# Loading the broadcast constants of a GRU-and-attention kernel from GpSimd in the first block instead of from SyncE in the last

## The chip, the cores and the metric

The kernel runs on one core of a Trainium2 chip. Its engines are TensorE (PE in the rows; PEld is its weight load), VectorE (DVE), ScalarE (ACT), GpSimd (POOL) and SyncE (SP). SP only issues transfers here. The metric is the device time of one execution in microseconds (us), as the median of several runs.

## The reference, cut to what matters

Two layers, each added to its input. `x` is 32 sequences x 64 steps x 512 features, all in 32-bit floats.

```python
def cell(h, x):                       # layer 0: a GRU over the 64 steps
    gi = x @ W_ih + b_ih
    gh = h @ W_hh + b_hh
    r = sigmoid(i_r + h_r); z = sigmoid(i_z + h_z)
    n = tanh(i_n + r * h_n)
    return (1.0 - z) * n + z * h
x = x + gru(x, h0=cond)
# layer 1: the 64 steps are summed in 8 blocks; a softmax over the blocks
keys = block_repr @ Wk.T
keys = keys / rms(keys) * rms_weight
attn = softmax(keys . cond[1])        # over 8 blocks
proj = (attn . block_repr) @ Wo.T     # one row per sequence
x = x + layernorm(x + proj) * ln_gamma + ln_beta
```

## The kernel before

**Layout.** 128 partitions hold 4 feature chunks x 32 sequences, so a state is one 128x128 tile. The 64 steps run one after the other in 8 blocks of S = 8 steps; four steps are a quad. The first block (`peeled` or `first`) and the last one (`last=True`) are written out, the six between them are a hardware loop. Steps of a block are numbered from 0 below.

**One step.** PE multiplies the turned state `h_t` with `w_hh` (L618, 32 matmuls, "the gates"). ACT takes the sigmoid (L475), DVE and ACT make the new state between them (L839, L841, L844, L845, L747, L754), and DVE turns it in three parts (L760), of which the first lets PE begin the next step. After its gates PE computes the input product `gi` for the step five ahead (L581, 12 matmuls of 128x384). DVE adds the bias `b_in` to that product and keeps it in `gi_tok` (`keep_gi`, L738), SP moves it into `gi` (L240), and ACT seeds the gates' bank from there (L444) in the step before it is needed. Four such moves fill a quad, and the fourth is waited for first.

**Beside the steps.** After every quad DVE adds the residual (L768) and reduces it (L773, L778, L784), and POOL adds `beta` (`quad_work`, L366). In the last block PE also makes the block keys (`keys`, L595), ACT squares them (`square_keys`, L451), and DVE takes their product with `wq` (`keys_dot`, L802). `wq` and `wq_rec` are `rms_weight` times the query row, in two layouts; DVE forms them with two multiplications (L888, L889) at the end of step 4 of the last block, after waiting for `consts_in`.

**The start.** SP loads `w_ih`, then `w_hh`, each in four pieces of 768 KB, waiting for an earlier piece before each further one. Then it waits for `w_hh_in[2]` and issues two broadcast loads of 768 KB, `b_ih` into `b_in` and `b_hh` into scratch in `cx_all` (L309 and L311). POOL waits for both and adds the reset and update parts of `b_hh` to `b_in` in four operations of 128x256 (L380); DVE waits for the first of them in step 0 and for one more in each of steps 0 to 2. Then POOL loads `beta`.

**Order.** Every engine has one queue, in the order in which its code is written; semaphores join them. A wait holds all that stands behind it on its engine.

Of the kernel before, what the change touches and what calls it, by code (L numbers as in the profile page):

```python
# [33 lines left out]
P = 128  # L34
NJ = D // P
# [11 lines left out]
def gru_block_attention(nc, x_rec_d, x_t_d, cond_d, w_ih_d, w_hh_d, b_ih_d, b_hh_d, rms_d, wk_t_d, wo_t_d, gamma_d,  # L47
# [5 lines left out]
    with ctx:  # L53
# [80 lines left out]
        b_hh_all = cx_all[:, 5 * NJ:8 * NJ, :].rearrange("p t u -> p (t u)")  # L134
# [17 lines left out]
        b_in_loaded, beta_in = sem("b_in_loaded"), sem("beta_in")  # L152
# [76 lines left out]
        def _(sp):  # L229
# [24 lines left out]
            def load_consts():  # L254
                sp.dma_start(q_row.rearrange("p (j u) -> p j u", j=NJ),
                             cond_d.rearrange("(j b) u -> b j u", j=NJ)[1:2].broadcast_to([P, NJ, P])
                             ).then_inc(consts_in, 16)
                sp.dma_start(wq[:], rms_d[None, :].broadcast_to([P, D])).then_inc(consts_in, 16)
                for tile, chunks in ((wq_rec[:], rms_d.rearrange("(j u) -> j u", j=NJ)),
                                     (q_row_rec, cond_d.rearrange("(j b) u -> j b u", j=NJ)[:, 1, :]),  # L260
                                     (gamma[:], gamma_d.rearrange("(j u) -> j u", j=NJ))):
                    sp.dma_start(tile, chunks[:, None, :].broadcast_to([NJ, B, P])).then_inc(consts_in, 16)

            def steps(i, first=False, last=False):
                for s in range(S):
# [13 lines left out]
                    if last and s == 2:  # L279
                        load_consts()  # L280
# [5 lines left out]
            def load_w_hh(k):  # L286
# [47 lines left out]
        def _(pool):  # L334
# [43 lines left out]
            for j in range(NJ):  # L378
                rz_cols = b_in[:, j * G3 + P:(j + 1) * G3]
                pool.tensor_tensor(rz_cols, rz_cols, b_hh_all[:, j * G3:j * G3 + 2 * P], ALU.add  # L380
                                   ).then_inc(b_in_ready, 1)
            pool.dma_start(beta[:], beta_d.rearrange("(j u) -> j u", j=NJ)[:, None, :].broadcast_to([NJ, B, P])
                           ).then_inc(beta_in, 16)
            pool.wait_ge(beta_in, 16)
# [24 lines left out]
        def _(act):  # L409
# [61 lines left out]
            def step(i, s, last=False):  # L471
# [628 lines left out]
```

## Time and profile before

| | us |
|---|---|
| median of 3 runs | 402.97 |
| the three runs | 402.37, 402.97, 404.12 |
| the profiled execution | 404.12 |
| its span | 402.3 |
| PE busy | 359.9 (89%) |
| DVE busy | 287.7 (72%) |
| ACT busy | 136.0 (34%) |
| POOL busy | 59.5 (15%) |

The profiled execution is the slowest of the three; 1.8 us of it lie around the span. Times in the rows count from the start of the span. A row of the timeline gives start, duration, engine, line, operation, the tile written and the tiles read, and the shape; "xN" stands for N instructions merged into one row, and the bracket tells how long the engine idled before it and what ended that.

### The profile page before, as it was taken

Reading aid. Unit: us, or ns where it says so; the run is one execution under the profiler, and the core shown is the slowest. Engines: PE = TensorE matmul, PEld = TensorE weight load, DVE = VectorE, ACT = ScalarE, POOL = GpSimd, SP = SyncE. Lnnn points to the kernel's source line nnn. Section 1 sums busy time; section 2 is a strip of 40 time slices with the busy share of each in tenths; the row PEclk is TensorE's granted clock in tenths of the full one; section 3 lists DMA queues with packets and bytes.
Section 4 is the critical chain, followed back from the end, with each engine's and each line's share of the span. In section 5 each row is a group of like instructions: output and inputs, shape, how many; then the busy total and the mean of one; then the engine's idle time right before and its main releaser. Section 6 shows DMA issues by size and latency. Waiting matters only on the chain.

```text
span 402.3 us, 9322 instructions
## 1 busy us (share of the span) xinstructions
PE 359.9 (89%) x3102; PEld 212.6 (53%) x3102; DVE 287.7 (72%) x1192; ACT 136.0 (34%) x494; POOL 59.5 (15%) x69
## 2 busy tenths in 40 slices
PE   7999999999999999999999999999999997856300
PEld 4545656565656565656565656565656532623100
DVE  2626767776777677767776777677767667799997
ACT  4502232323232323232323232323234543446532
POOL 3012101010101010101010101010101010263563
PEclk9999999999999999999999999999999999896955
DMA  6956525222222222222222222222221230000234
GB/s 231 399 215 134 174 64 170 66 69 65 66 63 67 62 66 63 67 62 66 63 67 62 66 63 67 63 65 63 67 63 42 65 93 26 2 0 1 104 157 156
DMA packets 18368, 35.46 MB, mean 88 GB/s; under 512 B 1940, under 2 KB 10652, under 8 KB 18348
## 3 DMA queue, kind: packets, MB, share of 16 engines
q1 hardware_dynamic: 18268, 35.15, 29.3%
q8 instruction: 10, 0.16, 0.2%
q0 software_dynamic: 80, 0.07, 0.1%
q14 instruction: 10, 0.08, 0.1%
HBM read 19.21 MB, written 4.19 MB: 58 GB/s over the span
## 4 chain that ended last, share of the span: by engine, by line
PE 73%; DVE 15%; DMA 8%; SPq 1%; issue 1%; POOL 1%; ACT 0%; DVEq 0%; POOLq 0%
PE gates_ps L618 38%; PE gi_ps L581 32%; DVE cx_all L1009 5%; DMA xb_all<-in_w_ih_dram 3%; DVE cx_all L1030 2%; DMA w_hh<-in_w_hh_dram 2%; DMA gamma<-in_gamma_dram 2%; DMA cx_all<-in_b_hh_dram 1%; DVE cx_all L1058 1%; PE third_ps L682 1%; PE third_ps L618 1%; DVE w_hh L1001 1%; PE fourth_ps L618 1%; DVE w_hh L995 1%; DVE cx_all L1025 1%
## 5 line engine op out<-in xcount | busy, mean ns | idle before, releaser
L618 PE MATMUL gates_ps<-w_hh,h_t 128*32 128x384 f32 x1920 | 167.3, 489 | 2.4 <-DVE h_t L760 2.1
L618 PEld LDWEIGHTS gates_ps<-w_hh,h_t 128*32 128x32 f32 x1920 | 56.7, 109 | 84.5 <-issue 54.4
L581 PE MATMUL gi_ps<-w_ih_hi,xt_hi 128*128 128x384 f32 x240 | 86.8, 362 | 0.0
L475 ACT ACTIVATE rz<-gates_ps 128x256 f32<-128x256 f32 x60 | 23.0, 384 | 171.3 <-PE gates_ps L618 171.3
L581 PE MATMUL gi_ps<-w_ih_lo,xt_hi 128*128 128x384 f32 x240 | 80.9, 337 | 0.0
L581 PE MATMUL gi_ps<-w_ih_hi,xt_lo 128*128 128x384 f32 x240 | 80.7, 336 | 0.0
L839 DVE TENSOR_TENSOR rz<-gates_ps,rz 128x128 f32<-128x128 f32 x60 | 17.5, 292 | 80.2 <-ACT rz L475 80.2
L581 PEld LDWEIGHTS gi_ps<-w_ih_hi,xt_hi 128*128 128x128 f32 x240 | 45.0, 188 | 37.5 <-issue 36.8
L366 POOL TENSOR_TENSOR xb_all<-x,beta 128x512 f32 (+1 forms) x16 | 21.2, 1322 | 175.9 <-DVE x L768 175.9
L581 PEld LDWEIGHTS gi_ps<-w_ih_lo,xt_hi 128*128 128x128 f32 x240 | 45.1, 188 | 0.0
L581 PEld LDWEIGHTS gi_ps<-w_ih_hi,xt_lo 128*128 128x128 f32 x240 | 45.1, 188 | 0.0
L760 DVE STREAM_TRANSPOSE h_t<-hist 128x32 f32<-128x32 f32 x189 | 36.5, 217 | 2.4 <-issue 0.2
L754 DVE TENSOR_TENSOR hist<-zh,n 128x32 f32<-128x32 f32 (+1 forms) x192 | 34.2, 201 | 2.2
L738 DVE TENSOR_TENSOR gi_tok<-gi_ps,b_in 128x384 f32<-128x384 f32 x60 | 33.1, 551 | 2.0 <-POOL b_in L380 1.5
L747 DVE SCALAR_TENSOR_TENSOR n<-rz,n 128x32 f32<-128x32 f32 (+1 forms) x192 | 31.0, 189 | 0.0
L484 ACT ACTIVATE n<-n 128x32 f32<-128x32 f32 (+1 forms) x128 | 28.9, 256 | 3.8 <-DVE n L844 3.8
L435 ACT ACTIVATE gates_ps<-bhh_n 128x128 f32<-128x128 f32 x60 | 16.9, 281 | 21.5 <-DVE rz L839 21.5
L444 ACT ACTIVATE gates_ps<-gi 128x256 f32<-128x256 f32 x60 | 22.5, 375 | 1.9 <-DMA gi<-gi_tok 0.3
L844 DVE TENSOR_TENSOR n<-rz,gi 128x32 f32<-128x32 f32 x120 | 21.6, 222 | 0.0
L406 POOL TENSOR_TENSOR cx_all<-cx_all,xb_all 128x1024 f32<-128x1024 f32 x7 | 17.5, 2501 | 16.4 <-DVE cx_all L1009 15.4
L372 POOL COPY br_all<-br_cur 128x128 f32 x7 | 2.0, 289 | 100.0 <-DVE br_turned L792 100.0
L784 DVE TENSOR_REDUCE bs<-x 128x128 f32<-128x512 f32 x15 | 16.1, 1074 | 0.0
(197 smaller groups left out, 332.7 us busy)
## 6 DMA issues: line engine op xcount, KB each, us to landing
gi<-gi_tok SPq DMA_DIRECT2D x60, 192.0 KB, 3.3
x<-in_x_rec_dram SPq DMA_DIRECT2D x16, 256.0 KB, 2.8
x_t<-in_x_t_dram SPq DMA_DIRECT2D x15, 256.0 KB, 3.2
out_dram<-cx_all SPq DMA_DIRECT2D x7, 512.0 KB, 2.6
xb_all<-in_w_ih_dram SPq DMA_DIRECT2D x4, 768.0 KB, 6.9
w_hh<-in_w_hh_dram SPq DMA_DIRECT2D x4, 768.0 KB, 7.9
wo_t<-in_wo_t_dram SPq DMA_DIRECT2D x1, 1024.0 KB, 5.4
wk_t<-in_wk_t_dram SPq DMA_DIRECT2D x1, 1024.0 KB, 5.5
```

What stands on the lines that cost most here:

```text
L366: pool.tensor_tensor(xb_all[:, bass.ds(quad * Q, Q), :], x1[:], over_steps(beta), ALU.add).then_inc(xb_ready, 1)
L444: act.activation(gates_ps[:, P:3 * P], gi[:, (s // Q) % 2, first + P:first + G3], ACT.Copy).then_inc(seeded, 1)
L475: act.activation(rz[:], gates_bank(t)[:, P:3 * P], ACT.Sigmoid).then_inc(rz_ready, 1)
L484: act.activation(n[:, c], n[:, c], ACT.Tanh).then_inc(n_ready, 1)
L581: mm = pe.matmul(gi_ps[tok][:, 0:G3], a[:, k, :], w[:, k, gi_cols(j)], start=(k == 0 and a is xt_hi and w is w_ih_hi), stop=(k == NJ - 1 a ...
L618: mm = pe.matmul(gates_bank(t)[j * B:(j + 1) * B, P:], h_t[:, k * B:(k + 1) * B], chunk(w_hh, k, j), start=False, stop=(k == NJ - 1), skip ...
L738: dve.tensor_tensor(gi_tok[:, tok, :], gi_ps[tok][:, 0:G3], b_in[:, gi_cols(j)], ALU.add).then_inc(gi_tok_ready, 1)
L747: dve.scalar_tensor_tensor(out=n[:, c], in0=z[:, c], scalar=1.0, in1=n[:, c], op0=ALU.subtract, op1=ALU.mult).then_inc(terms_ready, 1)
L754: dve.tensor_tensor(hist[:, s, c], zh[:, c], n[:, c], ALU.subtract).then_inc(h_ready, 1)
L760: dve.transpose(h_t[:, c], hist[:, s, c]).then_inc(ht_ready, 1)
L844: dve.tensor_tensor(n[:, c], r[:, c], i_n[:, c], ALU.add).then_inc(n_pre_ready[number], 1)
L1009: ins = dve.scalar_tensor_tensor(out=cx_all[:, c * C + t, :], in0=u_of(c, t), scalar=rstd[:, c * C + t:c * C + t + 1], in1=gamma[:], op0=A ...
```

## The change

- **Bias loads.** They wait for the second piece of `w_hh` in place of the third. Of `b_hh` only the reset and update columns are loaded, four runs of 1 KB per partition, 512 KB in place of 768 KB.
- **Bias sum.** POOL adds all four parts in one operation of 128x1024. DVE's further waits on it in steps 0 to 2 are gone, since the first covers all.
- **Constants.** The five loads that SP issued in step 2 of the last block, and `beta`, are issued by POOL right after the bias sum. POOL waits for all six before its first `quad_work`.
- **Products.** The two multiplications that form `wq` and `wq_rec` are in step 6 of the first block, with the wait for all six loads. ACT and `keys_dot` no longer wait for `wq_ready`.
- **`keys_dot(0)`** stands at the end of step 4 of the last block instead of step 5.

```diff
-            sp.wait_ge(w_hh_in[2], 16)
+            sp.wait_ge(w_hh_in[1], 16)
             sp.dma_start(b_in[:], b_ih_d.rearrange("j n -> (j n)")[None, :].broadcast_to([P, 3 * D])
                          ).then_inc(b_in_loaded, 16)
-            sp.dma_start(b_hh_all, b_hh_d.rearrange("j n -> (j n)")[None, :].broadcast_to([P, 3 * D])
-                         ).then_inc(b_in_loaded, 16)
+            sp.dma_start(b_hh_rz, b_hh_d[None, :, 0:2 * P].broadcast_to([P, NJ, 2 * P])).then_inc(b_in_loaded, 16)
...
             pool.wait_ge(b_in_loaded, 32)
-            for j in range(NJ):
-                rz_cols = b_in[:, j * G3 + P:(j + 1) * G3]
-                pool.tensor_tensor(rz_cols, rz_cols, b_hh_all[:, j * G3:j * G3 + 2 * P], ALU.add
-                                   ).then_inc(b_in_ready, 1)
-            pool.dma_start(beta[:], beta_d.rearrange("(j u) -> j u", j=NJ)[:, None, :].broadcast_to([NJ, B, P])
-                           ).then_inc(beta_in, 16)
-            pool.wait_ge(beta_in, 16)
+            rz_cols = b_in[:].rearrange("p (j n) -> p j n", j=NJ)[:, :, P:]
+            pool.tensor_tensor(rz_cols, rz_cols, b_hh_rz, ALU.add).then_inc(b_in_ready, 1)
+            pool.wait_ge(w_hh_in[NJ - 1], 16)
+            for tile, chunks in ((gamma[:], gamma_d.rearrange("(j u) -> j u", j=NJ)),
+                                 (beta[:], beta_d.rearrange("(j u) -> j u", j=NJ)),
+                                 (wq_rec[:], rms_d.rearrange("(j u) -> j u", j=NJ)),
+                                 (q_row_rec, cond_d.rearrange("(j b) u -> j b u", j=NJ)[:, 1, :])):
+                pool.dma_start(tile, chunks[:, None, :].broadcast_to([NJ, B, P])).then_inc(consts_in, 16)
+            pool.dma_start(q_row.rearrange("p (j u) -> p j u", j=NJ),
+                           cond_d.rearrange("(j b) u -> b j u", j=NJ)[1:2].broadcast_to([P, NJ, P])
+                           ).then_inc(consts_in, 16)
+            pool.dma_start(wq[:], rms_d[None, :].broadcast_to([P, D])).then_inc(consts_in, 16)
+            pool.wait_ge(consts_in, 16 * 6)
             quad_work(0)
...
                 if last and s in (4, 6):
-                    if s == 4:
-                        act.wait_ge(wq_ready, 2)
                     square_keys(s // 2 - 2)
...
                 if last and s == 4:
-                    dve.wait_ge(consts_in, 16 * 5)
-                    dve.tensor_tensor(wq[:], wq[:], q_row, ALU.mult).then_inc(wq_ready, 1)
-                    dve.tensor_tensor(wq_rec[:], wq_rec[:], q_row_rec, ALU.mult).then_inc(wq_ready, 1)
-                if last and s == 5:
                     keys_dot(0)
...
             for s in range(S):
                 step(0, s, peeled=True)
+                if s == 6:
+                    dve.wait_ge(consts_in, 16 * 6)
+                    dve.tensor_tensor(wq[:], wq[:], q_row, ALU.mult).then_inc(wq_ready, 1)
+                    dve.tensor_tensor(wq_rec[:], wq_rec[:], q_row_rec, ALU.mult).then_inc(wq_ready, 1)
```

`load_consts` and its call on SP are removed, and so are DVE's waits for `wq_ready` in `keys_dot` and for `b_in_ready` in steps 0 to 2.

VectorE, the end of step 4 of the last block and the begin of step 5, in the kernel before; the first two rows turn the last parts of the state, L778 centres a quad, L888 and L889 form the query weights, L839 opens step 5:

```order
L760 STREAM_TRANSPOSE h_t<-hist 128x32 [waits h_ready]
L760 STREAM_TRANSPOSE h_t<-hist 128x64 [waits h_ready]
L778 SCALAR_TENSOR_TENSOR cx_all<-small_ps,x 128x512 [waits mean_ready]
L888 TENSOR_TENSOR wq<-wq,keys_sq 128x512 [waits consts_in]
L889 TENSOR_TENSOR wq_rec<-wq_rec,keys_wq 128x128
L839 TENSOR_TENSOR rz<-gates_ps,rz 128x128 [waits rz_ready]
L841 TENSOR_TENSOR zh<-rz,hist 128x32
```

The two multiplications stand between the quad's centring and the next step. The same place in the changed kernel (L769 is what L778 was, L792 is `keys_dot`, L829 is L839):

```order
L751 STREAM_TRANSPOSE h_t<-hist 128x32 [waits h_ready]
L751 STREAM_TRANSPOSE h_t<-hist 128x64 [waits h_ready]
L769 SCALAR_TENSOR_TENSOR cx_all<-small_ps,x 128x512 [waits mean_ready]
L792 ISA keys_wq,key_dot<-gi_ps,wq 128x512 [waits key_sq_ready]
L792 ISA key_dot 128x1
L829 TENSOR_TENSOR rz<-gates_ps,rz 128x128 [waits rz_ready]
L831 TENSOR_TENSOR zh<-rz,hist 128x32
```

The multiplications and the wait for the loads have left, and the dot product of the keys has come from step 5. GpSimd after its set-up, in the kernel before; L380 is the bias sum, L366 the first `quad_work`:

```order
L380 TENSOR_TENSOR b_in<-b_in,cx_all 128x256 [waits b_in_loaded,made]
L380 TENSOR_TENSOR b_in<-b_in,cx_all 128x256 x3
L382 DMA beta<-in_beta_dram 128x1x128
L366 TENSOR_TENSOR xb_all<-x,beta 128x512 [waits x1_ready,beta_in]
```

And in the changed kernel (L366 is now the bias sum, L353 the `quad_work`; `keys_wq` and `keys_sq` are the tiles that the query row passes through):

```order
L366 TENSOR_TENSOR b_in<-b_in,cx_all 128x4x256 [waits b_in_loaded,made]
L372 DMA gamma<-in_gamma_dram 128x1x128 [waits w_hh_in3]
L372 DMA beta<-in_beta_dram 128x1x128
L372 DMA wq_rec<-in_rms_weight_dram 128x1x128
L372 DMA keys_wq<-in_cond_dram 128x1x128
L373 DMA keys_sq<-in_cond_dram 128x4x128
L376 DMA wq<-in_rms_weight_dram 128x512
L353 TENSOR_TENSOR xb_all<-x1,beta 128x512 [waits x1_ready,consts_in]
```

Four sums have become one, and one load has become six, all ahead of the first `quad_work`.

## Rows read from the trace of the kernel before

**Rows 1.** The page, shares of the chain that ended last, by engine.

```profile
PE 73%; DVE 15%; DMA 8%; SPq 1%; issue 1%; POOL 1%; ACT 0%; DVEq 0%; POOLq 0%
```

**Rows 2.** Timeline of the last block, steps 4 to 6: TensorE.

```profile
324.55 2.79 PE L618 MATMUL gates_ps<-w_hh,h_t 128*32 128x384 f32 x32 [0.19 <-ACT gates_ps L444]
327.26 1.98 PE L595 MATMUL gi_ps<-wk_t,br_t 128*128 128x512 f32 x4
...
329.44 2.79 PE L618 MATMUL gates_ps<-w_hh,h_t 128*32 128x384 f32 x32
...
336.05 2.79 PE L618 MATMUL gates_ps<-w_hh,h_t 128*32 128x384 f32 x32 [1.94 <-DVE h_t L760]
```

**Rows 3.** Timeline, same stretch: ScalarE and VectorE.

```profile
327.40 0.38 ACT L475 ACTIVATE rz<-gates_ps 128x256 f32<-128x256 f32 x1 [1.65 <-PE gates_ps L618]
...
329.97 0.65 DVE L778 SCALAR_TENSOR_TENSOR cx_all<-small_ps,x 128x512 f32<-128x512 f32 x1
...
332.51 0.69 DVE L888 TENSOR_TENSOR wq<-wq,keys_sq 128x512 f32<-128x512 f32 x1 [1.90 <-DMA gamma<-in_gamma_dram]
...
333.44 0.60 ACT L451 ACTIVATE keys_sq<-gi_ps 128x512 f32<-128x512 f32 x1 [4.35 <-DVE wq_rec L889]
...
334.03 0.38 ACT L475 ACTIVATE rz<-gates_ps 128x256 f32<-128x256 f32 x1
...
337.54 0.68 DVE L802 CUSTOM_DVE_ANT_0 keys_wq<-gi_ps,wq 128x512 f32<-128x512 f32 x1
```

**Rows 4.** One window of the start; last columns: clock, DMA share, GB/s.

```profile
22.00:23.00 1.00, 0.98 (x16) 0.19 (x8) 0.00 (x0) 0.00 (x0) 0.00 (x0) 1.00 0.10 43
```

**Rows 5.** Chain that ended last, in the start: start, us, what.

```profile
22.39 0.33 SPq L309
22.77 5.68 DMA cx_all<-in_b_hh_dram
...
35.36 2.31 PE gi_ps L581 x12
```

**Rows 6.** Timeline of the start, steps 0 to 2, all engines.

```profile
24.29 0.85 PE L618 MATMUL first_ps<-w_hh,h_t 128*32 128x384 f32 x8 [0.93 <-DMA w_hh<-in_w_hh_dram]
...
27.22 0.34 DVE L754 TENSOR_TENSOR hist<-zh,n 128x32 f32<-128x32 f32 x2
27.36 2.79 PE L618 MATMUL keys_ps<-w_hh,h_t 128*32 128x384 f32 x32
28.59 2.82 POOL L380 TENSOR_TENSOR b_in<-b_in,cx_all 128x256 f32<-128x256 f32 x4 [22.89 <-DMA cx_all<-in_b_hh_dram]
29.36 1.25 DVE L738 TENSOR_TENSOR gi_tok<-gi_ps,b_in 128x384 f32<-128x384 f32 x2 [1.52 <-POOL b_in L380]
...
30.07 0.44 PE L581 MATMUL gi_ps<-w_ih_hi,xt_hi 128*128 128x384 f32 x1
...
32.57 2.79 PE L618 MATMUL third_ps<-w_hh,h_t 128*32 128x384 f32 x32
```

**Rows 7.** Groups by line of GpSimd, shapes apart: busy us, mean ns of one.

```profile
L406 POOL TENSOR_TENSOR cx_all<-cx_all,xb_all 128x1024 f32<-128x1024 f32 x7 | 17.5, 2501 | 16.4 <-DVE cx_all L1009 15.4 <-DVE cx_all L1025 0.9
```

**Rows 8.** Timeline of the tail: GpSimd and VectorE.

```profile
384.44 5.18 POOL L406 TENSOR_TENSOR cx_all<-cx_all,xb_all 128x1024 f32<-128x1024 f32 x2 [2.12 <-DVE cx_all L1009]
...
387.34 2.31 DVE L995 TENSOR_TENSOR w_hh<-w_hh 128x16 f32<-128x16 f32 x1
```

**Rows 9.** DMA issues from 21, 29, 33 and 50 us on: KB, us to landing.

```profile
b_in<-in_b_ih_dram SPq DMA_DIRECT2D x1, 768.0 KB, 3.8
...
beta<-in_beta_dram POOLq DMA_DIRECT2D x1, 64.0 KB, 6.7
...
gi<-gi_tok SPq DMA_DIRECT2D x1, 192.0 KB, 5.1
...
gi<-gi_tok SPq DMA_DIRECT2D x10, 192.0 KB, 3.3
```

**Rows 10.** Timeline of the first block, begin of step 7: VectorE.

```profile
61.02 0.29 DVE L839 TENSOR_TENSOR rz<-gates_ps,rz 128x128 f32<-128x128 f32 x1 [1.74 <-ACT rz L475]
```

More of the change, by code:

```diff
@@ L133, in gru_block_attention @@
         own_rows = cx_all[:, 3 * NJ + 1, :]
-        b_hh_all = cx_all[:, 5 * NJ:8 * NJ, :].rearrange("p t u -> p (t u)")
+        b_hh_rz = cx_all[:, 5 * NJ:7 * NJ, :].rearrange("p (j c) u -> p j (c u)", j=NJ)
         zeros = cx_all[:, 3 * NJ, :]
@@ L151, in gru_block_attention @@
         warmed, bias_laid, bias_kept = sem("warmed"), sem("bias_laid"), sem("bias_kept")
-        b_in_loaded, beta_in = sem("b_in_loaded"), sem("beta_in")
+        b_in_loaded = sem("b_in_loaded")
         first_seeded, pe_warmed, zeros_made = sem("first_seeded"), sem("pe_warmed"), sem("zeros_made")
@@ L252, in load_residual @@
                 sp.dma_start(x1[:], x_rec_d[:, bass.ds(quad * Q, Q), :]).then_inc(x_res_ready, 16)
[L254 to L262, printed above, removed]
             def steps(i, first=False, last=False):
@@ L278, in steps @@
                         move_gi(i, s)
-                    if last and s == 2:
-                        load_consts()
             def load_w_ih(k):
@@ L796, in keys_dot @@
                 rows = slice(0, (4 - group) * B)
-                dve.wait_ge(wq_ready, 2)
                 dve.wait_ge(key_sq_ready, group + 1)
@@ L866, in step @@
                     keep_gi(Q, Q)
-                if peeled and s < Q - 1:
-                    dve.wait_ge(b_in_ready, s + 2)
                 if not (last and t + 5 >= T):
```

## The prediction, made before the changed kernel ran

> **What bounds the kernel now.** I read the chain of waits first. TensorE carries 73% of it [rows 1], and through the loop the chain is a plain alternation of gates (2.7 us) and input product (2.3 us). In a full step TensorE never waits, so nothing that VectorE, GpSimd or the transfers save there moves the end. A change like this can pay only where TensorE stands still: in the start, in the steps of the last block that have no input product, and in the tail. The timeline shows two such places that the change touches. The reader should look at the idle brackets on TensorE and ask, for each, what ended it.
>
> **Place one, the last block.** The gates of step 5 start at 329.44, those of step 6 not before 336.05, with TensorE idle for 1.94 us ahead of them [rows 2]. The steps on both sides take 4.9 us (324.55 to 329.44). What is late is ScalarE. It should have read the gates of step 5 right after they were done, as it did one step earlier: 327.40 less 324.55 is 2.85 us after the begin of the gates, so at 329.44 + 2.85 = 332.29. It started at 334.03 [rows 3]. In between it stood 4.35 us in front of `square_keys`, waiting for the products of VectorE, which themselves waited for the last of five loads until 332.51 [rows 3].
>
> In the changed kernel nothing of that is left: the loads are 290 us old, and ScalarE needs only the keys, which TensorE has made by 327.26 + 1.98 = 329.24 [rows 2]. Gain: 334.03 - 332.29 = **1.74 us**. What is late next? `keys_dot(0)` moves into this step. It can start when the quad's centring ends (329.97 + 0.65 = 330.62) and takes about 0.8 us (0.68 and its accumulator read) [rows 3]. It ends at 331.4, while VectorE's next step starts behind ScalarE's 332.29 + 0.4. So it is covered by the gates of step 5, with 1.3 us to spare, and the full 1.74 stands. In step 5, where it was before, it leaves a hole on VectorE that nobody waits for. The five issues taken from SP cost nothing there and save nothing: the next item on SP waits for step 5 anyway.
>
> **Place two, the start.** Here the change speeds up a load and lengthens what follows it. Before, `b_in` was issued at 22.39 and landed 3.8 us later, at 26.2; `b_hh` was issued at 22.77 and landed 5.68 us later, at 28.45 [rows 5, 9]. GpSimd began its sum at 28.59 and VectorE took the first quarter at 29.36 after waiting 1.52 us; TensorE's next product followed at 30.07, which is 0.71 us behind [rows 6].
>
> When does the sum start now? The issue moves from the third to the second piece of `w_hh`, some 1.9 us earlier (the third landed at 22.39, the fourth at 24.29 [rows 5, 6], and I take the same distance for the second). But an earlier issue is not an earlier landing. Between 22 and 23 us the DMA engines were only 10% busy [rows 4], and yet the fourth piece landed at 24.29: one or two engines were far behind the rest, and a load is complete only when the last engine is done. For those the queue had no hole: 24.29, then 26.2 for `b_in`, 1.9 us for each 768 KB. So they gain only by the smaller size, a third of the 2.25 us between 26.2 and 28.45, that is 0.75 us, and the sum would start at 28.59 - 0.75 = 27.85. The ends: if the laggards follow the issue after all, 28.59 - 1.9 - 0.75 = 25.9; if runs of 1 KB give back what the size saves, 28.6 as before. I take 28.0, near the first working, since the landings of the pieces bear it out.
>
> How long is the sum? It is one operation of 128x1024. The tail's operations of that shape took 2.50 us on average [rows 7]; four separate ones took 2.82 [rows 6]. I take 2.5. Then `b_in` is ready at 30.5, where its first quarter was ready at 29.3 before. VectorE starts at 30.57, 1.21 us later than before, and TensorE's product at 31.28; with 2.31 us [rows 5] it ends at 33.59, where the gates of step 2 started at 32.57 before [rows 6]. Cost: **1.02 us**. The state of step 1 would be there by 33.4, so it is the product that is late. One operation in place of four thus saves GpSimd 0.3 us and costs TensorE 1 us, because only the first quarter was urgent. The cost is the start of the sum less 26.98: 0.5 for a start at 27.5, 1.6 for 28.6, up to 0.4 more if the sum takes the 2.9 of four.
>
> **The rest of the change.** The two multiplications (0.69 and, from the gap to the next row, some 0.3 us) go into step 6 of the first block. VectorE was idle for 1.74 us before step 7 [rows 10], so they fit with 0.7 us to spare, if the loads are there. The waits on `b_in_ready` in steps 0 to 2 were met. GpSimd's wait for the fourth piece of `w_hh` is met too. Its six loads are issued from 30.5 on; queued behind them on GpSimd is the first `quad_work`, wanted at some 45 us.
>
> **Sum.** -1.74 + 1.02 = -0.72 us. The profiled execution should go from a span of 402.3 to 401.6 us. It was 1.15 us above the median of the three; I take the difference over to the median: 402.97 - 0.72 = **402.3 us**. About 0.5%, or 2 us, is what a measurement of this kernel can tell from no change, and this is below it. With the bounds of the start alone: 401.7 to 402.9.
>
> **Rival 1, the sum blocks the state.** In the tail a multiplication of 16 columns on VectorE, with both inputs in SBUF, took 2.31 us, and ended when GpSimd's sum of 128x1024 did (384.44 + 5.18 = 389.62) [rows 8]. So VectorE and GpSimd exclude each other for such pairs, for the whole operation. The Trainium skill, SBUF — State Buffer, section "Who interferes with whom", says the same: a VectorE instruction with two SBUF inputs waits until a GpSimd one that reads SBUF has finished, and the one that comes first wins. By that rule, the trace agrees, an earlier load is worse than a later one here. The last such operations of step 0 run at 27.22 to 27.56 [rows 6]. If the sum starts before some 27.4, one of them waits until it ends, and TensorE gets the state some 2.3 us late, less the 0.2 us that the wait for the bias costs now: 2.1 us in place of 1.02. Result: -1.74 + 2.1 = +0.4, 403.3 us. For it: the early issue. Against it: the laggards, which put the start at 27.85. The margin is half a microsecond. Chance 0.15.
>
> **Rival 2, the loads hold up the moves of the product.** One state-input move took 5.1 us while `beta` was in flight, against 3.3 in the loop [rows 9]. The fourth move of a quad has no slack to speak of: the gates at 324.55 waited 0.19 us for the seeding behind one [rows 2]. Now six loads are in flight where one was, from 31 to perhaps 43 us, and the fourth move of the quad is issued at some 39.5. Price up to 1.8 us, I take 1.2: 403.5 us. The skill's page DMA: Bandwidth & Descriptors, section "Issuing engines are not separate DMA queues", states that transfers of all issuing engines share the same 16 DMA engines and interleave, so that issuing them from GpSimd would shield nobody. Chance 0.18.
>
> **Rival 3, the loads come too late.** `beta` took 6.7 us from issue to landing [rows 9]. If the six ran one behind the other, the last would land at 30.5 + 6 x 6.7 = 70.7. It decides from 61.1 on (61.02 shifted by 1.0, less the 0.9 of the multiplications). VectorE would stand in step 6 for 9.6 us with TensorE behind it: -0.72 + 9.6, 411.8 us, slower. For it: I have only one load of this kind to look at. Against it: `beta` held GpSimd far shorter than it took to land. Chance 0.04.
>
> **Rival 4, the start costs nothing,** because the sum starts at 27.5 or is shorter than 2.5: near -1.6, 401.3 us. Chance 0.11.
>
> **How the numbers follow.** The forecast has 0.52, the rivals 0.15, 0.18, 0.04 and 0.11. The likeliest case gives 402.3 us. The range goes from 401.2, which takes in most of rival 4, to 403.9, which takes in rivals 1 and 2. Faster by over 0.5% needs more than 2.0 us; only rival 4 with a tail that falls well comes near it: 0.11. Slower by over 0.5% is rival 3 and the worst of rivals 1 and 2 together: 0.07. Within 0.5%: 0.82.
>
> **What would show it.** In the last block: gates of steps 5 and 6 about 4.9 us apart, no idle time of ScalarE before `square_keys` beyond the keys', `keys_dot(0)` over before the next sigmoid. In the start: the sum's start time (27.4 parts forecast and rival 1), its length, VectorE's wait for it, and whether an operation with two SBUF inputs in step 0 is stretched. Then the landing time of the fourth move of the quad near 40 us, and VectorE's wait for the loads in step 6, which should be none. I am wrong if the start costs under 0.3 or over 2 us, or if the last block gives back less than 1.5.

## The result: 6.6 us slower, and where they went

| | before | changed |
|---|---|---|
| median, us (4 runs each) | 402.67 | 409.23 |
| the runs, us | 401.77 to 404.12 | 408.44 to 409.87 |
| ratio with 95% interval | 1 | 1.016 [1.0134, 1.0184] |
| span of the profiled execution | 402.3 | 407.0 |
| PE busy | 359.9 (89%) | 361.7 (89%) |

The two profiled spans differ by 4.7 us, the medians by 6.6, since the profiled execution of before (404.12 us) lay above its median and that of the changed kernel (408.77 us) below its own. I account for the 4.7. The shares of the chain hardly moved against [rows 1], but one entry is new in the page's list by line, a wait for the input product's move (4% of 407 us, 16 us):

```profile
PE 72%; DVE 15%; DMA 9%; SPq 1%; issue 1%; POOL 1%; ACT 0%; DVEq 0%; ACTq 0%; POOLq 0%
PE gates_ps L609 40%; PE gi_ps L572 31%; DVE cx_all L998 5%; DMA gi<-gi_tok 4%; DVE cx_all L1019 2%; DMA xb_all<-in_w_ih_dram 2%; DMA w_hh<-in_w_hh_dram 2%; DMA cx_all<-in_b_hh_dram 2%; DVE cx_all L1047 1%; DVE w_hh L990 1%; DVE w_hh L965 1%; DVE w_hh L984 1%; POOL b_in L366 1%; DVE cx_all L1014 1%; PE gi_ps L586 0%
```

To place the loss I took the start of the gates of each of the 64 steps from TensorE's timeline, in both traces, and compared the distances:

| stretch (starts of the gates) | before | changed | difference |
|---|---|---|---|
| span's start to step 1 | 27.36 | 26.30 | -1.06 |
| step 1 to 2 | 5.21 | 5.68 | +0.47 |
| step 3 to 4 | 5.01 | 11.32 | **+6.31** |
| step 4 to 5 | 5.12 | 7.71 | **+2.59** |
| last block, step 5 to 6 | 6.61 | 4.88 | **-1.73** |
| all other steps together | 291.63 | 291.29 | -0.34 |
| last gates to the span's end | 61.36 | 59.82 | -1.54 |
| sum | 402.3 | 407.0 | +4.7 |

The gates of steps 3 and 4 in the kernel before, 5.01 us apart:

```profile
37.60 2.79 PE L618 MATMUL fourth_ps<-w_hh,h_t 128*32 128x384 f32 x32
42.61 2.79 PE L618 MATMUL gates_ps<-w_hh,h_t 128*32 128x384 f32 x32
```

The 1.06 us at the beginning are not the change's: experiment 5, whose start is that of the kernel before, has 26.06. The forecast gain in the last block is there, and it is buried under 8.9 us in the first block. Timeline of the changed kernel, steps 3 and 4 of the first block (columns as in [rows 6]; L729 is `keep_gi`, L240 the move of the product, L258 the load of `wo_t`, L437 ScalarE's seeding, L609 the gates):

```profile
38.86 0.56 DVE L729 TENSOR_TENSOR gi_tok<-gi_ps,b_in 128x384 f32<-128x384 f32 x1 [1.39 <-DMA gi<-gi_tok]
...
39.45 0.55 SPq L240 DMA_DIRECT2D gi<-gi_tok  x1
...
40.04 0.97 SPq L258 DMA_DIRECT2D wo_t<-in_wo_t_dram  x1
...
45.89 0.56 DVE L729 TENSOR_TENSOR gi_tok<-gi_ps,b_in 128x384 f32<-128x384 f32 x1 [3.42 <-DMA gi<-gi_tok]
...
47.85 0.39 ACT L437 ACTIVATE gates_ps<-gi 128x256 f32<-128x256 f32 x1 [6.61 <-DMA gi<-gi_tok]
...
48.30 1.51 PE L609 MATMUL gates_ps<-w_hh,h_t 128*32 128x384 f32 x8 [5.86 <-ACT gates_ps L437]
```

The fourth move of the quad was issued at 39.45. ScalarE, which waits for it, went on at 47.85, 8.4 us after the issue, where a move takes 3.3 [rows 9]. TensorE, with its product of step 3 done, stood 5.86 us behind ScalarE. The view of the moves' own line in the changed kernel gives the slowest and who waited:

```profile
who waited for it (us, times):
  DVE gi_tok L729: 7.2, 3
  ACT gates_ps L437: 6.9, 2
...
DMA to landing us min/median/max: 3.3/3.3/10.6
```

A move took 3.3 us in the median and 10.6 at worst. What else was in flight were GpSimd's six loads, issued from 29.00 to 33.3. The two large ones, from the DMA issues between 29 and 60 us of the same kernel (KB, us to landing):

```profile
keys_sq<-in_cond_dram POOLq DMA_DIRECT2D x1, 256.0 KB, 11.1
wq<-in_rms_weight_dram POOLq DMA_DIRECT2D x1, 256.0 KB, 12.2
```

Issued at 31.91 and 32.70, they landed near 43.0 and 44.9. The third move landed only after that, at 45.8, and the fourth at 47.8. The other transfers of SP were late as well: `wo_t` (1024 KB, issued at 40.04) took 11.0 us instead of 5.4.

The second part of the loss, 2.59 us, has another place. The gates of step 4 took 5.35 us instead of 2.79. Windows of the changed kernel (stretch, its length, busy us of PE, PEld, DVE, ACT and POOL, then clock, DMA share and GB/s):

```profile
38.00:40.00 2.00, 1.76 (x24) 0.49 (x16) 1.14 (x2) 0.17 (x1) 0.00 (x0) 1.00 0.98 33
40.00:42.00 2.00, 1.92 (x11) 1.93 (x12) 1.71 (x13) 0.88 (x4) 0.00 (x0) 1.00 0.87 33
46.00:47.00 1.00, 0.00 (x0) 0.00 (x0) 0.45 (x2) 0.00 (x0) 0.00 (x0) 0.93 1.03 237
47.00:48.00 1.00, 0.00 (x0) 0.00 (x0) 0.97 (x2) 0.15 (x1) 0.16 (x1) 0.50 1.03 367
49.00:51.00 2.00, 2.00 (x20) 0.67 (x16) 0.00 (x0) 0.00 (x0) 0.11 (x1) 0.50 1.06 226
```

Read the clock column: TensorE did nothing from 42.4 on, the granted clock fell from 1.00 (2.4 GHz) to 0.50 (1.2 GHz) near 47, and stayed there until 53, so nearly all of the gates of step 4 ran at half speed. Read the last two columns in the first two rows as well: the DMA engines count as busy (0.98 and 0.87) while 33 GB/s arrive. In the kernel before, the same two stretches show a share of 0.25 at 73 GB/s and of 0.76 at 197 GB/s. The share is not a share of occupation in the strict sense: it passes 1 in three of the rows, so the times of packets on one engine overlap in it.

**The start.** Rows of the changed kernel that answer [rows 6] (L366 is the bias sum, L745 the new state, L572 the product):

```profile
26.17 0.34 DVE L745 TENSOR_TENSOR hist<-zh,n 128x32 f32<-128x32 f32 x2
26.30 0.16 PEld L609 LDWEIGHTS keys_ps<-w_hh,h_t 128*32 128x32 f32 x8 [0.25 <-DVE h_t L751]
...
26.68 2.37 POOL L366 TENSOR_TENSOR b_in<-b_in,cx_all 128x1024 f32<-128x1024 f32 x1 [20.97 <-DMA cx_all<-in_b_hh_dram]
...
29.08 1.02 DVE L729 TENSOR_TENSOR gi_tok<-gi_ps,b_in 128x384 f32<-128x384 f32 x2 [2.29 <-POOL b_in L366]
...
29.70 0.44 PE L572 MATMUL gi_ps<-w_ih_hi,xt_hi 128*128 128x384 f32 x1 [0.61 <-DVE gi_tok L729]
```

The sum began at 26.68 and took 2.37 us. The last operation of VectorE with two SBUF inputs in step 0 ended at 26.51, 0.17 us before it. VectorE waited 2.29 us for the sum, and TensorE's product followed 0.62 us behind VectorE. The step from 1 to 2 became 0.47 us longer, but all of it lies earlier than before.

**The last block.** Rows that answer [rows 2, 3] (L444 is `square_keys`, L792 `keys_dot`, L468 the sigmoid):

```profile
337.26 0.60 ACT L444 ACTIVATE keys_sq<-gi_ps 128x512 f32<-128x512 f32 x1 [0.20 <-PE gi_ps L586]
...
337.41 2.79 PE L609 MATMUL gates_ps<-w_hh,h_t 128*32 128x384 f32 x32
...
338.51 0.67 DVE L792 CUSTOM_DVE_ANT_0 keys_wq<-gi_ps,wq 128x512 f32<-128x512 f32 x1
...
340.25 0.38 ACT L468 ACTIVATE rz<-gates_ps 128x256 f32<-128x256 f32 x1 [2.30 <-PE gates_ps L609]
...
342.29 2.79 PE L609 MATMUL gates_ps<-w_hh,h_t 128*32 128x384 f32 x32 [0.21 <-DVE h_t L751]
```

The gates are 4.88 us apart, ScalarE no longer waits for VectorE but 0.20 us for the keys, and `keys_dot` is over at 339.2, 1 us before the sigmoid ends its wait.

### The profile page after: what moved, and what is told of

Same layout as the page of the kernel before. It is cut to its first block, busy times and chain, and to the rows that moved or that the text cites. A ratio compares the mean times of both kernels' runs of the same rounds, so it can differ in the third digit from the quotient of the medians.

```text
span 407.0 us, 9316 instructions
## 1 busy us (share of the span) xinstructions
PE 361.7 (89%) x3102; PEld 211.4 (52%) x3102; DVE 287.0 (71%) x1192; ACT 136.1 (33%) x494; POOL 62.4 (15%) x71
## 4 chain that ended last, share of the span: by engine, by line
PE 72%; DVE 15%; DMA 9%; SPq 1%; issue 1%; POOL 1%; ACT 0%; DVEq 0%; ACTq 0%; POOLq 0%
PE gates_ps L609 40%; PE gi_ps L572 31%; DVE cx_all L998 5%; DMA gi<-gi_tok 4%; DVE cx_all L1019 2%; DMA xb_all<-in_w_ih_dram 2%; DMA w_hh<-in_w_hh_dram 2%; DMA cx_all<-in_b_hh_dram 2%; DVE cx_all L1047 1%; DVE w_hh L990 1%; DVE w_hh L965 1%; DVE w_hh L984 1%; POOL b_in L366 1%; DVE cx_all L1014 1%; PE gi_ps L586 0%
## 5 line engine op out<-in xcount | busy, mean ns | idle before, releaser
L609 PE MATMUL gates_ps<-w_hh,h_t 128*32 128x384 f32 x1920 | 169.8, 495 | 6.5 <-ACT gates_ps L437 5.9
L609 PEld LDWEIGHTS gates_ps<-w_hh,h_t 128*32 128x32 f32 x1920 | 57.2, 110 | 90.3 <-issue 52.7
L572 PE MATMUL gi_ps<-w_ih_hi,xt_hi 128*128 128x384 f32 x240 | 86.9, 362 | 0.9 <-DVE gi_tok L729 0.6
L468 ACT ACTIVATE rz<-gates_ps 128x256 f32<-128x256 f32 x60 | 23.1, 385 | 175.7 <-PE gates_ps L609 175.7
L572 PE MATMUL gi_ps<-w_ih_hi,xt_lo 128*128 128x384 f32 x240 | 80.6, 336 | 0.0
L572 PE MATMUL gi_ps<-w_ih_lo,xt_hi 128*128 128x384 f32 x240 | 80.4, 335 | 0.0
L829 DVE TENSOR_TENSOR rz<-gates_ps,rz 128x128 f32<-128x128 f32 x60 | 17.5, 291 | 84.9 <-ACT rz L468 84.9
L572 PEld LDWEIGHTS gi_ps<-w_ih_hi,xt_hi 128*128 128x128 f32 x240 | 45.0, 187 | 39.1 <-issue 36.8
L353 POOL TENSOR_TENSOR xb_all<-x,beta 128x512 f32 (+1 forms) x16 | 21.2, 1324 | 182.9 <-DVE x L759 182.9
L572 PEld LDWEIGHTS gi_ps<-w_ih_lo,xt_hi 128*128 128x128 f32 x240 | 45.1, 188 | 0.0
L572 PEld LDWEIGHTS gi_ps<-w_ih_hi,xt_lo 128*128 128x128 f32 x240 | 45.1, 188 | 0.0
L729 DVE TENSOR_TENSOR gi_tok<-gi_ps,b_in 128x384 f32<-128x384 f32 x60 | 33.1, 553 | 9.5 <-DMA gi<-gi_tok 7.2
L745 DVE TENSOR_TENSOR hist<-zh,n 128x32 f32<-128x32 f32 (+1 forms) x192 | 34.3, 201 | 2.2
L437 ACT ACTIVATE gates_ps<-gi 128x256 f32<-128x256 f32 x60 | 22.5, 375 | 8.5 <-DMA gi<-gi_tok 6.9
L835 DVE TENSOR_TENSOR zh<-rz,hist 128x96 f32<-128x96 f32 x64 | 16.1, 252 | 0.0
```

The costliest lines, as they stand in the source:

```text
L353: pool.tensor_tensor(xb_all[:, bass.ds(quad * Q, Q), :], x1[:], over_steps(beta), ALU.add).then_inc(xb_ready, 1)
L437: act.activation(gates_ps[:, P:3 * P], gi[:, (s // Q) % 2, first + P:first + G3], ACT.Copy).then_inc(seeded, 1)
L468: act.activation(rz[:], gates_bank(t)[:, P:3 * P], ACT.Sigmoid).then_inc(rz_ready, 1)
L572: mm = pe.matmul(gi_ps[tok][:, 0:G3], a[:, k, :], w[:, k, gi_cols(j)], start=(k == 0 and a is xt_hi and w is w_ih_hi), stop=(k == NJ - 1 a ...
L609: mm = pe.matmul(gates_bank(t)[j * B:(j + 1) * B, P:], h_t[:, k * B:(k + 1) * B], chunk(w_hh, k, j), start=False, stop=(k == NJ - 1), skip ...
L729: dve.tensor_tensor(gi_tok[:, tok, :], gi_ps[tok][:, 0:G3], b_in[:, gi_cols(j)], ALU.add).then_inc(gi_tok_ready, 1)
```

## The experiments

Theory T: the early loads hold up the moves of the product on the DMA engines, and the low clock behind the stall adds to it. The rivals were GpSimd's own queue as the cause, the sum or its loads as the cause, and the position of the loads in time. All times are medians; each ratio is to the kernel before on the same chip, with its 95% interval. The ratio differs by up to 0.15% from the quotient of the two medians, so a difference of under 0.6 us between medians says nothing here. In the first batch before had 403.32 us (19 runs), in the second 403.01 (13), in the third 402.91 (23).

**1. The loads behind the first quad's work (from the changed kernel).** `beta` is still loaded first, the other five follow `quad_work(0)`; the multiplications move to step 0 of the last block.

```diff
+            pool.dma_start(beta[:], ...).then_inc(beta_in, 16)
+            pool.wait_ge(beta_in, 16)
+            quad_work(0)
             for tile, chunks in ((gamma[:], ...), (wq_rec[:], ...), (q_row_rec, ...)):
...
-            pool.wait_ge(consts_in, 16 * 6)
-            quad_work(0)
```

> The changed kernel with five of GpSimd's six loads issued after its first quad_work instead of ahead of it (beta stays ahead), and the two multiplications in step 0 of the last block. Theory A, the loads hold up the moves of the input product of the first quad: the 6.3 us between steps 3 and 4 and the 2.6 us of slow gates in step 4 go, and the time is near 409.2 - 8.9 = 400.3 us; the moves issued at 30 to 40 us land in 5 us or less. Theory B, the early bias load and the single long sum are what costs: the time stays above 407 us, since that part is unchanged.

Measured: 402.93 us, 1.0006 [0.9978, 1.0033]. The stall of steps 3 to 5 is gone (5.14 and 5.13), and a smaller one has come with the loads: step 7 to 8 takes 6.94 us. The move issued at 48.17 landed after 11.5 us. Timeline of this kernel:

```profile
59.74 0.56 DVE L730 TENSOR_TENSOR gi_tok<-gi_ps,b_in 128x384 f32<-128x384 f32 x1 [1.91 <-DMA gi<-gi_tok]
...
64.28 2.79 PE L610 MATMUL gates_ps<-w_hh,h_t 128*32 128x384 f32 x32 [0.97 <-ACT gates_ps L438]
```

The delay travels with the loads, which are issued from 44.96 to 48.4 here. VectorE waited 1.91 us for the late move and TensorE lost 1.9 us instead of 6.3, about what the last block gives back.

**2. The bias part alone (from the kernel before).**

```diff
-            sp.wait_ge(w_hh_in[2], 16)
+            sp.wait_ge(w_hh_in[1], 16)
...
+            sp.dma_start(b_hh_rz, b_hh_d[None, :, 0:2 * P].broadcast_to([P, NJ, 2 * P])).then_inc(b_in_loaded, 16)
...
+            pool.tensor_tensor(rz_cols, rz_cols, b_hh_rz, ALU.add).then_inc(b_in_ready, 1)
```

> The kernel before with the bias part of the change alone: load after the second piece of w_hh, 512 KB, one sum. Beta and the constants as before. Theory A: within 1 us of the kernel before, 402 to 403.7 us; the step from the gates of step 1 to those of step 2 takes about 5.7 us instead of 5.2, and the fourth piece of w_hh does not land later. Theory B: 406 us or more.

Measured: 403.63 us, 0.9999 [0.9964, 1.0035]. No difference, so the 6.6 us don't come from here. Step 1 to 2 takes 5.65 us, as in the changed kernel.

**3. The loads on SP, right behind the fourth move (from the kernel before).** `load_consts` stays on SP and is called in step 6 of the first block; the multiplications go to step 0 of the last block, `keys_dot(0)` to its step 4.

```diff
-                    if last and s == 2:
+                    if first and s == 6:
                         load_consts()
```

> The kernel before with the last block's part alone: SP's five constant loads stay on SP and are issued after the fourth move of the second quad in step 6 of the first block, the multiplications are in step 0 of the last block, keys_dot(0) in step 4. If the last block gives back only the wait of ScalarE, 1.74 us: 400.9 us. If removing TensorE's 1.94 us of idle time also keeps the granted clock at its upper level in the tail, where it was at the lower one from 346 to 350 us before: 1.4 us more, 399.5 us. If loads on SP's own queue hold up the moves as those of GpSimd did: above 405 us.

Measured: 408.15 us, 1.0133 [1.0053, 1.0214]. GpSimd issues none of the five here, and the loss is 4.8 us, with a wide interval (4 runs). The stall sits behind the place where the loads now are: SP issues them from 58.38 to 64.1, and steps 10 to 11 and 11 to 12 take 9.34 and 7.89 us. Of the second, 2.6 us are again gates at a granted clock of 0.50 (5.35 us instead of 2.79). Timeline of this kernel, and the issues from 55 to 70 us:

```profile
81.31 1.51 PE L616 MATMUL gates_ps<-w_hh,h_t 128*32 128x384 f32 x8 [4.26 <-DVE h_t L758]
```

```profile
wk_t<-in_wk_t_dram SPq DMA_DIRECT2D x1, 1024.0 KB, 13.6
gi<-gi_tok SPq DMA_DIRECT2D x3, 192.0 KB, 10.5
```

Three moves took 10.5 us in the median, the slowest of this kernel 13.6. So the delay does not need GpSimd's queue. The last block's step 5 to 6 is 4.88 us here too.

**4. TensorE kept busy through the stall (from the changed kernel).** 30 matmuls whose result nobody reads stand behind the product of step 3.

```diff
+                if first and s == 3:
+                    for _ in range(30):
+                        pe.matmul(small_ps[:, 0:G3], xt_hi[:, 0, :], w_ih_hi[:, 0, 0:G3], start=True, stop=True)
```

> The changed kernel with 30 further matmuls of 128x384, of which nothing is read, behind the input product of step 3 of the first block, where TensorE stands idle for 5.9 us. If the 5.35 us of the gates of step 4 (2.79 elsewhere) are the clock at its lower level after the idle time, they take 2.8 us and the time is 409.2 - 2.6 = 406.6 us. If they are slow because of the transfers in flight, nothing changes, 409.2 us. If the extra matmuls run longer than the wait, the step gets up to 1 us later.

Measured: 407.3 us, 1.0106 [1.0041, 1.0171]. Timeline of this kernel and one of its windows:

```profile
42.34 5.37 PE L616 MATMUL small_ps<-w_ih_hi,xt_hi 128*128 128x384 f32 x30
48.25 2.79 PE L609 MATMUL gates_ps<-w_hh,h_t 128*32 128x384 f32 x32 [0.55 <-ACT gates_ps L437]
```

```profile
49.00:51.00 2.00, 2.00 (x29) 0.60 (x21) 0.00 (x0) 0.00 (x0) 0.00 (x0) 1.00 1.05 216
```

The stall stays (step 3 to 4: 11.31 us), the gates behind it take 2.79 us at a granted clock of 1.00, and step 4 to 5 takes 5.13 us instead of 7.71. So in the profiled execution 2.6 us of the loss are the clock after the idle time, and 6.3 are the wait. The medians give back less, 1.9 us (409.23 to 407.3).

**5. The last block's gain without any early load (from the kernel before).** The query row gets a place of its own, so that ScalarE's squares, which overwrite it before, need not wait for the multiplications. These move to step 5, in front of `keys_dot(0)`.

```diff
-        q_row, q_row_rec = keys_sq[:], keys_wq[:, 0:P]
+        q_row = cx_all[:, T - Q:T, :].rearrange("p t u -> p (t u)")
+        q_row_rec = keys_wq[:, 0:P]
...
-                    if s == 4:
-                        act.wait_ge(wq_ready, 2)
...
-                if last and s == 4:
+                if last and s == 5:
                     dve.wait_ge(consts_in, 16 * 5)
```

> The kernel before, with the query row loaded into steps 60 to 63 of cx_all instead of into keys_sq, so that ScalarE's square_keys need not wait for the multiplications, and these moved from step 4 to step 5 of the last block. All loads stay where they were: on SP, in the last block, behind the last move. If ScalarE's wait was the whole cost in the last block, steps 5 to 6 take 4.9 us instead of 6.6, and with the clock kept at its upper level in the tail the time is 3.1 us below the kernel before; without the clock's part 1.7 us below. If the loads, which landed at 332.5 us, come late for step 5 as well, no change.

Measured: 400.4 us, 0.9946 [0.9925, 0.9967]. It beats both kernels. Timeline of this kernel's last block (L452 squares, L617 gates, L887 the multiplication):

```profile
327.38 0.60 ACT L452 ACTIVATE keys_sq<-gi_ps 128x512 f32<-128x512 f32 x1 [0.19 <-PE gi_ps L594]
...
332.41 2.79 PE L617 MATMUL gates_ps<-w_hh,h_t 128*32 128x384 f32 x32 [0.21 <-DVE h_t L759]
333.90 0.67 DVE L887 TENSOR_TENSOR wq<-wq,cx_all 128x512 f32<-128x512 f32 x1
```

The squares start right behind the keys, and the multiplications lie in VectorE's idle time 6.5 us later. ScalarE's wait was what the late loads cost here; moving the loads was not needed. In time the interval allows a gain of 1.3 to 3.0 us, which takes in the 1.73 us of that wait.

**6, 7. Which of the loads (both from the changed kernel).** In 6 GpSimd issues the four loads of 64 KB early, and SP the query row and `rms_weight` into `wq` in step 2 of the last block. In 7 it is the reverse: `beta` and the two of 256 KB are early, the other three late. Multiplications and waits in both are where they were before the change.

```diff
+                    if last and s == 2:
+                        sp.dma_start(q_row.rearrange("p (j u) -> p j u", j=NJ), ...).then_inc(late_in, 16)
+                        sp.dma_start(wq[:], rms_d[None, :].broadcast_to([P, D])).then_inc(late_in, 16)
...
-            pool.wait_ge(consts_in, 16 * 6)
+            pool.wait_ge(consts_in, 16 * 4)
```

> The changed kernel with only the four loads of 64 KB issued by GpSimd in the start; the two of 256 KB (the query row and the norm weights for wq) are issued by SP in the last block, step 2, with the multiplications and the wait in step 4. If the two large loads hold up the moves (the query row alone is 512 runs of 512 bytes): no stall after step 3, near 400.5 us. If the four small ones do, which the kernel before had one of: the stall stays, near 409 us. If it goes by bytes, a third of the stall: near 403 us.

> The reverse: GpSimd issues beta and the two loads of 256 KB in the start, SP the three of 64 KB in the last block. If the large loads hold up the moves: near 409 us, with the fourth move of the first quad landing 7 us or more after its issue. If the small ones do: near 401 us.

Measured: 6 gives 403.0 us, 1.0018 [0.999, 1.0045]; 7 gives 408.63 us, 1.0152 [1.0118, 1.0185]. In 6 step 3 to 4 takes 7.02 us, a stall of 2.0, and the two loads left to SP were in time for the last block, whose steps from 3 on are all 4.9 us; gain and loss cancel. The gates of step 4 in 6:

```profile
44.09 2.79 PE L609 MATMUL gates_ps<-w_hh,h_t 128*32 128x384 f32 x32 [0.85 <-ACT gates_ps L435]
```

In 7 the same step takes 11.99 us, 7.0 more than before, and the step behind it its usual 5.12. Here TensorE stood ahead of the product of step 3:

```profile
46.14 0.69 PE L574 MATMUL gi_ps<-w_ih_hi,xt_hi 128*128 128x384 f32 x1 [5.36 <-DVE xt_lo L723]
```

The product took 3.8 us instead of 2.3, at a granted clock of 0.50 from 47 to 49. So of the 7.0 us some 5.4 are the wait and 1.6 the clock, and they compare with all 8.9 us of the changed kernel. The four small loads cost about what one of them suggested; the two large ones carry most of the loss. The last block has no stall in 7 either, with three small loads left in it (step 5 to 6: 4.88 us).

**8. The loads issued by ScalarE (from the changed kernel),** after its step 0.

```diff
+                if s == 0:
+                    for tile, chunks in ((gamma[:], ...), (beta[:], ...), (wq_rec[:], ...), (q_row_rec, ...)):
+                        act.dma_start(tile, chunks[:, None, :].broadcast_to([NJ, B, P])).then_inc(consts_in, 16)
+                    act.dma_start(q_row.rearrange("p (j u) -> p j u", j=NJ), ...).then_inc(consts_in, 16)
+                    act.dma_start(wq[:], rms_d[None, :].broadcast_to([P, D])).then_inc(consts_in, 16)
```

> The changed kernel with the six loads issued by ScalarE after step 0, at about the same time, instead of by GpSimd. If the loads themselves hold up the moves on the shared DMA engines, the stall stays, near 409 us. If it is GpSimd's software queue that does, it goes, near 400.5 us; ScalarE's six issues may cost up to 1 us in step 1.

Measured: 411.81 us, 1.0233 [1.0207, 1.0259], the slowest of all. Timeline of this kernel:

```profile
43.83 0.56 DVE L729 TENSOR_TENSOR gi_tok<-gi_ps,b_in 128x384 f32<-128x384 f32 x1 [11.66 <-DMA gi<-gi_tok]
...
45.82 4.91 PE L609 MATMUL fourth_ps<-w_hh,h_t 128*32 128x384 f32 x32 [8.85 <-DVE h_t L751]
```

Step 2 to 3 takes 13.92 us. The slowest move took 14.1 us, the longest of all kernels. Two things differ from the changed kernel besides the queue: ScalarE issues the loads from 25.22 to 29.5, 4 us earlier, and SP's issue of an `x_t` load at 30.33 took 4.58 us instead of 0.58, so that the next move was issued at 34.96 instead of 31.02. How much of the longer stall is due to either was not tried. Whoever issues these loads, the moves wait: GpSimd, SP and ScalarE all did it.

**9, 10. Query row or `rms_weight` (both as 7, with one of the two large loads early).** Both load `beta` and then 256 KB from GpSimd at 29.9 us. In 9 that is the query row, four runs of 512 bytes for each partition; in 10 it is `wq`, one run of 2 KB for each.

```diff
-            pool.dma_start(wq[:], rms_d[None, :].broadcast_to([P, D])).then_inc(consts_in, 16)
-            pool.wait_ge(consts_in, 16 * 6)
+            pool.wait_ge(consts_in, 16 * 2)
```

(This is 9. In 10 the query row's load is the one that leaves.)

> The changed kernel with beta and the query row (256 KB in 512 runs of 512 bytes) issued by GpSimd in the start, and everything else, the norm weights for wq (256 KB in 128 runs of 2 KB) among it, by SP in the last block. If the number of short runs is what holds up the moves: nearly the whole stall stays, 407 us or more. If it is the bytes: half of it, near 404 us.

> The same with wq's load in the start and the query row in the last block. Equal in bytes, a quarter of the runs. If the number of short runs counts: no stall beyond what beta and one load cause, 400 to 402 us. If the bytes: near 404 us.

Measured: 9 gives 408.12 us, 1.014 [1.0091, 1.0189]; 10 gives 404.26 us, 1.0037 [1.0013, 1.0061]. Same bytes, same queue, same moment, 3.9 us apart. In the first block alone they are further apart: from the gates of step 2 to those of step 5 it is 22.58 us in 9, 16.74 in 10 and 15.16 in the kernel before. In the last block 9 has 4.89 us from step 5 to 6 and 10 still 6.12, with the query row among its four late loads. The DMA issues from 28 to 31 us, the queue's row for 28 to 50 us (packets, MB, share of 16 engines), and one window, in 9:

```profile
keys_sq<-in_cond_dram POOLq DMA_DIRECT2D x1, 256.0 KB, 11.2
```

```profile
q0 software_dynamic: 160, 0.33, 27.3%
```

```profile
34.00:36.00 2.00, 2.00 (x19) 1.38 (x12) 1.26 (x6) 0.55 (x2) 0.00 (x0) 1.00 0.90 34
```

and in 10:

```profile
wq<-in_rms_weight_dram POOLq DMA_DIRECT2D x1, 256.0 KB, 5.6
```

```profile
q0 software_dynamic: 160, 0.33, 5.9%
```

```profile
34.00:36.00 2.00, 2.00 (x19) 1.38 (x12) 0.00 (x0) 0.38 (x1) 0.00 (x0) 1.00 0.99 147
```

Both queues carry `beta` and one large load in 160 packets. At a like share of busy engines (0.90 and 0.99), 34 GB/s arrive in 9 and 147 in 10. In time of one DMA engine the queue's rows say 0.273 x 16 x 22 = 96 us in 9 and 0.059 x 16 x 22 = 21 us in 10. With `beta` alone, in the kernel before, the same row of the same window is

```profile
q0 software_dynamic: 80, 0.07, 2.4%
```

which is 8 us. So the query row's packets took 88 us of engine time and those of `wq` 12: seven times as long for the same bytes. These prices add up elsewhere. 7 has 30.2% or 106 us (8 + 88 + 12 = 108), 6 has 8.3% or 29 us (four small loads: 32), and the changed kernel

```profile
q0 software_dynamic: 480, 0.79, 36.8%
```

or 130 us (4 x 8 + 88 + 12 = 132). 10 still pays something: step 2 to 3 takes 6.27 us, since VectorE waited 4.02 us for a move.

**11, 12. The version of experiment 5 with the earlier bias loads,** with four sums (11) and with one (12).

```diff
+            sp.wait_ge(w_hh_in[1], 16)
...
             for j in range(NJ):
                 rz_cols = b_in[:, j * G3 + P:(j + 1) * G3]
-                pool.tensor_tensor(rz_cols, rz_cols, b_hh_all[:, j * G3:j * G3 + 2 * P], ALU.add
+                pool.tensor_tensor(rz_cols, rz_cols, b_hh_rz[:, j, :], ALU.add
```

> The version with the query row apart and the multiplications in step 5, with the bias loads early and short as in the changed kernel, but the bias sum in four operations as before. If the earlier load is worth something once the first quarter is ready early, step 1 to 2 takes 5.0 us and the time is 0 to 0.7 us below that version's 400.4. If the laggard DMA engines decide when it lands, the same.

> The same with the one long bias sum of the changed kernel. From the profiles so far step 1 to 2 takes 5.65 us with it against 5.0 to 5.2 with four, so 0.5 to 0.7 us above the run with four sums. If the sum's length does not matter, equal to it.

Measured: 11 gives 400.43 us, 0.995 [0.993, 0.9969]; 12 gives 401.57 us, 0.9971 [0.9949, 0.9993]. The sum and VectorE's wait for it, first in 11:

```profile
26.77 2.81 POOL L380 TENSOR_TENSOR b_in<-b_in,cx_all 128x256 f32<-128x256 f32 x4 [21.06 <-DMA cx_all<-in_b_hh_dram]
...
27.53 1.25 DVE L736 TENSOR_TENSOR gi_tok<-gi_ps,b_in 128x384 f32<-128x384 f32 x2 [0.70 <-POOL b_in L380]
```

then in 12:

```profile
26.88 2.37 POOL L379 TENSOR_TENSOR b_in<-b_in,cx_all 128x1024 f32<-128x1024 f32 x1 [21.17 <-DMA cx_all<-in_b_hh_dram]
...
29.27 1.02 DVE L734 TENSOR_TENSOR gi_tok<-gi_ps,b_in 128x384 f32<-128x384 f32 x2 [2.27 <-POOL b_in L379]
```

One operation is 0.44 us shorter than four and lets VectorE begin 1.74 us later. Step 1 to 2 takes 5.65 us in 12 and 5.00 in 11, and the gates of step 4 start 1.0 us later. The medians differ by 1.1 us in the same sense, though the intervals of the two ratios overlap, so the loss in time is likely and not shown. The earlier and smaller load by itself brings nothing that the runs can tell: the ratios of 11 and 5 are 0.995 and 0.9946.

## Why the prediction was wrong, step by step

- **The last block** (gain 1.74 us): right, measured 1.73, and by the steps given. ScalarE's wait went, `keys_dot(0)` was covered, and nothing else became late in this block.
- **The tail** was not in the sum. It is 1.54 us shorter in the profiled execution. Part of this is the clock: behind the last gates the twelve matmuls of 128x384 took 3.18 us before, where the granted clock was 0.50 from 347 to 350, and 2.34 in the changed kernel (rows below, before first). The hole that was closed may be the reason. The two profiles with the whole hole show a low clock close behind it: before at 347 to 350, experiment 2 at 335 to 339, where the gates of step 6 took 4.38 us. None of the other twelve has a low clock between step 5 of the last block and 12 us behind its last gates. But experiment 10, which keeps a step of 6.12 us there, is among these twelve, and two cases are few. Experiment 5 gains 2.6 us by its medians and 1.3 to 3.0 by its interval, so the runs don't show that more than the 1.73 us of waits comes back on average; whether the clock adds to it stays open.

```profile
345.60 3.18 PE L682 MATMUL third_ps<-w_ih_hi,xt_hi 128*128 128x384 f32 x12
```

```profile
351.85 2.34 PE L673 MATMUL third_ps<-w_ih_hi,xt_hi 128*128 128x384 f32 x12
```

- **The start of the sum** (28.0 us): wrong, it was 26.68, and 26.5 to 26.9 in ten of the eleven kernels that have the early loads (27.67 in experiment 7). "An earlier issue is not an earlier landing" was too strong: the issue moved by 2.95 us and the sum by 1.91. With the old loads it began at 27.1 to 28.6 (experiments 5 and 3, and before), so the gain is smaller than those 1.91 suggest, and the value lies within my ends of 25.9 and 28.6.
- **Its length** (2.5) and the 0.71 us to the product were about right: 2.37, and 29.70 less 29.08 is 0.62. By my own formula, cost = start less 26.98, a start at 26.68 costs nothing, which is what experiment 2 shows for the time. Rival 4 had the start free of cost already at 27.5, where the same formula gives 0.5 us. What the long sum wastes against four short ones showed only in the profiles of 11 and 12, about 1 us.
- **Rival 1** (the sum blocks the state) did not come, by 0.17 us. With my start of 28.0 the margin had looked like half a microsecond and more.
- **"The rest of the change" and rival 2** hold the step that failed. The sum put the effect of the six loads on the moves of the product at nothing, and only rival 2 gave it a price. The multiplications fitted and their loads were there in time, so rival 3 was rightly small. But the six loads were priced by the one row that I had, `beta` with 64 KB and a move of 5.1 us: "price up to 1.8 us, I take 1.2", with a chance of 0.18. That row prices the small loads well (experiment 6: 2.0 us). It says nothing about twelve times the bytes, and nothing about the query row, which alone took eleven times `beta`'s engine time. The trace of before had this load too, in the last block, where no move of the product is issued behind it; I read the five loads there only for when they landed, not for what they occupied. Measured in place of 1.2: 6.3 us of wait.
- **The clock behind the wait** was missing from rival 2 altogether. In the changed kernel the clock fell to 0.50 during the stall, and the gates behind it paid 2.6 us more by experiment 4's profile; in experiment 7 it was 1.6 us, in the product behind the wait. With both, and the start at no cost, the sum is 402.97 - 1.74 + 6.3 + 2.6 = 410.1 us, against 409.23 measured.

By the Trainium skill, DMA: Bandwidth & Descriptors, section "Issuing engines are not separate DMA queues", transfers started from any engine run on the same 16 DMA engines and interleave. The runs agree: experiments 3 and 8 issue the loads from SP and from ScalarE, and lose 1.3% and 2.3%.

## What to carry to other kernels

A load that is moved out of a quiet stretch must be priced where it goes, by the DMA time that it occupies there and by its shape, not by its bytes or its issue; look in the old trace for how long that very load takes and who else is then in flight. Before moving loads, ask what exactly waits for them: here it was ScalarE's reuse of a buffer, and giving the query row a place of its own gained 0.5% with every load left where it was. If only a part of a result is wanted first, it can be worth keeping the operation that makes it in parts (experiments 11 and 12, about 1 us, not beyond the noise). And a stall of TensorE can cost more than its length: look at the granted clock of the work behind it.

## What the runs showed of the hardware

- **Equal bytes, sevenfold time.** A broadcast of 256 KB in four runs of 512 bytes for each partition took 88 us of one DMA engine's time in its packets, one of 2 KB runs 12, both from GpSimd and in 80 packets each. While the first ran, 34 GB/s arrived at a share of 0.90 (experiment 9), against 147 at 0.99 with the second (experiment 10). The runs' count doesn't explain it: the four small loads of experiment 6 are 512 runs of 512 bytes too, and took 29 us. Whether the source's addresses, the same for every partition, or the way the load is cut makes the difference was not tried. Nor is engine time the whole price, and a high share is not the only sign of a crawl: in experiment 8 the queue of ScalarE showed 11.0% of 25 us, 44 us in 1200 packets, and from 32 to 38 us 27 to 29 GB/s arrived at a share of 0.10, yet the stall was the longest.
- **A move of 192 KB** that lands after 3.3 us otherwise took 10.6, 11.5, 12.4, 12.2 and 14.1 us at worst in the changed kernel and in experiments 1, 7, 9 and 8, though another engine had issued the loads in front of it.
- **The granted clock.** TensorE stood from 42.4 to 48.3; the clock was 0.93 between 46 and 47, and 0.50 from 47 until 53, well into the work that followed. The wait so cost 8.9 us in all, 2.6 of them while TensorE was busy again. In experiment 7 TensorE stood from 40.8 to 46.1, the clock was 0.58 between 46 and 47 and 0.71 between 49 and 50, with 0.50 between them, while the product ran.
